# A reordered VectorE chain, a second buffer of turned probabilities and later media loads in a cross-attention kernel

**Trace summary.** How to read it: one execution, slowest core, us unless ns; L and a number is a source line. 1 busy time by engine, 2 the same in 40 slices (tenths; PEclk the granted TensorE clock), 3 DMA queues, 4 the chain that set the end, 5 groups by cost and what they waited for, 6 DMA issues and landing times. The chain is left out here.

```text
span 1223.0 us, 23909 instructions
## 1 busy us (share of the span) xinstructions
PE 1084.6 (89%) x9332; PEld 759.5 (62%) x9332; DVE 793.0 (65%) x1661; ACT 548.9 (45%) x728; POOL 417.4 (34%) x739
## 2 busy tenths in 40 slices
PE   4459989899899898898998998869998899998998
PEld 2235666676676675775866866644446667775665
DVE  5453793894965956947948946176778773567382
ACT  5132362453353534523624533144456664566372
POOL 3432172581672654634726813000021121011010
PEclk9879989999999999899998999989999999999999
DMA  6251145345254353362453433232387771647341
GB/s 228 69 164 59 36 113 170 91 117 163 73 141 144 96 175 107 88 202 61 114 174 91 116 91 83 62 153 70 138 310 277 277 271 44 239 152 273 130 140 37
DMA packets 75223, 169.35 MB, mean 138 GB/s; under 512 B 20510, under 2 KB 40990, under 8 KB 65886
## 3 DMA queue, kind: packets, MB, share of 16 engines
q1 hardware_dynamic: 43216, 113.71, 27.0%
q0 software_dynamic: 18672, 28.10, 8.7%
q10 hardware_dynamic: 13214, 25.88, 6.6%
HBM read 110.45 MB, written 1.05 MB: 91 GB/s over the span
## 5 line engine op out<-in xcount | busy, mean ns | idle before, releaser
L740 PE MATMUL p_u<-probs_t,media_slots 128*128 128x256 f16 (+1 forms) x832 | 236.1, 284 | 48.1 <-DMA probs_t<-residual 27.9
L742 PE MATMUL p_u<-probs_t,media_slots 128*128 128x256 f16 (+1 forms) x832 | 236.4, 284 | 0.0
L741 PE MATMUL p_u<-probs_t,media_slots 128*128 128x256 f16 (+1 forms) x832 | 235.8, 283 | 0.0
L230 POOL DMA_DIRECT2D probs_t<-residual x256 | 126.0, 500 | 307.5 <-DVE residual L598 269.3
L740 PE MATMUL p_sim<-media_cols,q_keyspace 128*128 128x384 f16 (+3 forms) x640 | 185.8, 301 | 17.9 <-DMA media_cols<-probs 17.9
L1205 DVE SCALAR_TENSOR_TENSOR weights_split<-w_f,weights_split 128x512 f16<-128x512 f32 x288 | 178.6, 689 | 22.0 <-ACT weights_split L1102 21.5
L741 PE MATMUL p_sim<-media_cols,q_keyspace 128*128 128x384 f16 (+3 forms) x640 | 185.7, 302 | 0.0
L742 PE MATMUL p_sim<-media_cols,q_keyspace 128*128 128x384 f16 (+3 forms) x640 | 182.9, 300 | 0.0
L567 DVE CUSTOM_DVE_ANT_0 probs<-p_sim,mask_bias 128x384 f32<-128x384 f32 (+2 forms) x128 | 73.1, 571 | 133.5 <-PE p_sim L742 124.5
L1102 ACT ACTIVATE weights_split<-w_f 128x2048 f16<-128x2048 f32 x72 | 135.2, 1899 | 20.9 <-DMA w_f<-w 11.8
L365 ACT ACTIVATE probs<-probs,minus_row_max 128x1696 f32<-128x1696 f32 x32 | 54.7, 1709 | 184.0 <-DVE minus_row_max L576 184.0
(11 more groups left out here) (259 smaller groups left out, 2265.4 us busy)
## 6 DMA issues: line engine op xcount, KB each, us to landing
w_f<-w SPq DMA_DIRECT2D x72, 1024.0 KB, 5.5
media_slots<-ctx ACTq DMA_DIRECT2D x5, 3072.0 KB, 12.1
probs_t<-residual SPq DMA_DIRECT2D x256, 56.0 KB, 2.4
probs_t<-residual POOLq DMA_DIRECT2D x256, 56.0 KB, 2.1
media_cols<-probs SPq DMA_DIRECT2D x192, 48.0 KB, 2.3
media_cols<-probs POOLq DMA_DIRECT2D x160, 48.0 KB, 1.9
media_slots<-ctx SPq DMA_DIRECT2D x3, 1024.0 KB, 14.5
media_cols<-probs_pairs SPq DMA_DIRECT2D x64, 48.0 KB, 2.2
```

The costliest lines, as they stand in the source:

```text
L230: queue.dma_start(pT[t // 2][Q * c:Q * c + Q, t % 2, a, :, :], pturn[Q * a:Q * a + Q, c, :, :]).then_inc(ready[t], ONE_DMA)
L740: pe.matmul(out_, lhs[0], rhs[0], start=first, stop=False)
L741: pe.matmul(out_, lhs[0], rhs[1], start=False, stop=False)
L742: return pe.matmul(out_, lhs[1], rhs[0], start=False, stop=last)
```

**Starting point.**

| what | value |
|---|---|
| median of three runs | 1231.3 us (1227.04 to 1231.81) |
| the profiled execution, its span | 1224.8 us, 1223.0 us |
| PE busy | 1084.6 us (89%) |
| DVE busy | 793.0 us (65%) |
| ACT busy | 548.9 us (45%) |
| POOL busy | 417.4 us (34%) |
| loads of media by ScalarE, 3072 KB each | 12.1 us from issue to landing (median) |

**Task.**

```python
x = layernorm(x, gamma_media, beta_media)            # media: (8, 1601, 512)
latents = layernorm(latents, gamma_lat, beta_lat)    # (8, 64, 512)
kv = jnp.concatenate((x, latents * kv_gate), axis=1)
q = (latents @ Wq).reshape(b, n, HEADS, DIM_HEAD)
k = (kv @ Wk).reshape(b, f + n, HEADS, DIM_HEAD)
v = (kv @ Wv).reshape(b, f + n, HEADS, DIM_HEAD)
sim = jnp.einsum('bqhd,bkhd->bhqk', q * SCALE, k)
...
sim = jnp.where(valid_full[:, None, None, :], sim, NEG_INF)
attn = jax.nn.softmax(sim, axis=-1)
out = jnp.einsum('bhqk,bkhd->bqhd', attn, v).reshape(b, n, HEADS * DIM_HEAD)
return out @ Wout
```

**Patch.** DVE takes all four chunks of a block's scores, and its row maximum, before it splits and turns the block ahead of it; the statistics of the next media are spread over all four blocks; the low half of u comes ahead of the splitting of media tiles. Turned probabilities get a second buffer, for which small tensors are laid into unused parts of others. On GpSimd the queries of the next batch come ahead of the sends of probabilities, and at the start they go block by block. PE forms the next q_keyspace ahead of the first `attend`. ScalarE issues the loads of the next media, in two parts with a semaphore each, only after the last media group of the running batch has landed. The last media tile is loaded and multiplied in its full 128 rows (it was 96). At the start, some work on latents and weights moves between ScalarE and DVE (not shown).

```diff
-    KP = FULL * P + REM32
+    KP = MT * P
 ...
-    PARTS = [range(0, 6), range(6, 13)]
+    HALF = 6
+    PARTS = [range(0, 5), range(5, 13)]
 ...
-        pturn = xres[:].rearrange("p t d -> p (t d)")[:, 0:KT * P].rearrange("p (c k j) -> p c k j", c=NB, k=KT)
+        pturn2 = sb("probs_turned", [P, KT * P], F32)
+        pturn = [a.rearrange("p (c k j) -> p c k j", c=NB, k=KT) for a in (xres[:].rearrange("p t d -> p (t d)")[:, 0:KT * P], pturn2[:])]
 ...
-            for g in range(2):
-                send_media(pool, s_xu, 0, g, UPPER)
-            pool.wait_ge(s_lpl, NT)
-            queries(0)
+            for t in range(NT):
+                pool.wait_ge(s_lpl, t + 1)
+                queries(0, slice(t, t + 1))
+                if t % 2 == 1:
+                    send_media(pool, s_xu, 0, t // 2, UPPER)
             for g in range(2, len(GROUPS)):
                 send_media(pool, s_xu, 0, g, UPPER)
             for b in range(B):
+                if b < B - 1:
+                    if b > 0:
+                        pool.wait_ge(s_sim, NC * NT * b)
+                    queries(b + 1, slice(0, NT))
                 send_probs(pool, s_pu, b, 0, UPPER)
-                if b < B - 1:
-                    pool.wait_ge(s_sf, NC * NT * b + NC)
-                    queries(b + 1)
                 send_probs(pool, s_pu, b, 1, UPPER)
-                send_probs(pool, s_pu, b, 2, UPPER)
                 if b < B - 1:
                     media_rstd(b + 1, 0)
-                    media_rstd(b + 1, 1)
+                send_probs(pool, s_pu, b, 2, UPPER)
                 send_probs(pool, s_pu, b, 3, UPPER)
                 if b < B - 1:
+                    media_rstd(b + 1, 1)
                     pool.wait_ge(s_sim, NC * NT * (b + 1))
                     for g in range(len(GROUPS)):
                         send_media(pool, s_xu, b + 1, g, UPPER)
 ...
                     u_hi(b - 1, 1, 1)
                     act.wait_ge(s_u, 4 * b)
                 if not last:
+                    if b > 0:
+                        act.wait_ge(s_xt[-1], TURN * (b + 1))
+                        act.wait_ge(s_xu[-1], TURN * (b + 1))
                     load_media(b + 1)
                     act.wait_ge(s_mf, b + 1)
 ...
+                else:
+                    mask_bias(b + 1)
                 probs_hi(b, 3)
                 if not last:
-                    for k in range(0, 3):
-                        media_hi(b + 1, k)
+                    media_hi(b + 1, 0)
+                    media_hi(b + 1, 1)
                     for dt in range(DT):
                         q_hi(b + 1, dt)
-                    for k in range(3, 5):
-                        media_hi(b + 1, k)
                 u_hi(b, 0, 0)
                 if not last:
-                    for k in range(5, 7):
+                    for k in range(2, 5):
                         media_hi(b + 1, k)
-                    mask_bias(b + 1)
                 u_hi(b, 0, 1)
 ...
             def media_stats(b, ks):
-                if 0 in ks and b > 0:
-                    loads = sum(len(runs(i)) + (1 if i < B - 1 else 2) for i in range(1, b + 1) if i % 2 == b % 2)
-                    dve.wait_ge(s_x[b % 2], 16 * loads)
                 for k in ks:
-                    if b == 0 and (k % 4 == 0):
+                    if b == 0 and k % 4 == 0:
                         dve.wait_ge(s_x0[k // 4], 16)
-                    n = rows(k)
-                    dve.bn_stats(stats[0:n, k, :], slots[0:n, row_slot(b, k), :]).then_inc(s_st, 1)
+                    if b > 0 and k in (0, HALF):
+                        dve.wait_ge(s_x[k // HALF], 16 * loads(b, k // HALF))
+                    dve.bn_stats(stats[:, k, :], slots[:, row_slot(b, k), :]).then_inc(s_st, 1)
 ...
             def probs_lo(b, t):
                 dve.wait_ge(s_ph, NT * b + t + 1)
-                split_lo(pack16[:, 0:KP, 0], probs[:, t % 2, 0:KP], pack16[:, 0:KP, 1], rinv[:, t:t + 1])
-                for i in range(2):
-                    at = slice(LAT + i * NQ, LAT + (i + 1) * NQ)
-                    last = split_lo(pack16[:, at, 0], probs[:, t % 2, KP:KEYS], pack16[:, at, 1], rinv[:, t:t + 1])
-                last.then_inc(s_pl, 1)
+                split_lo(pack16[:, 0:KEYS, 0], probs[:, t % 2, :], pack16[:, 0:KEYS, 1], rinv[:, t:t + 1])
+                split_lo(pack16[:, KEYS:KEYS + NQ, 0], probs[:, t % 2, KP:KEYS], pack16[:, KEYS:KEYS + NQ, 1], rinv[:, t:t + 1]).then_inc(s_pl, 1)
 
             def turn_probs(b, t):
                 n = NT * b + t
                 dve.wait_ge(s_pl, n + 1)
-                if n > 0:
-                    dve.wait_ge(s_pt[(t - 1) % NT], TURN * (b + 1 if t > 0 else b))
-                    dve.wait_ge(s_pu[(t - 1) % NT], TURN * (b + 1 if t > 0 else b))
-                dve.transpose(pturn.rearrange("p c k j -> p k c j"), pack[:]).then_inc(s_tp, 1)
+                if n > 1:
+                    dve.wait_ge(s_pt[(t - 2) % NT], TURN * (b + 1 if t > 1 else b))
+                    dve.wait_ge(s_pu[(t - 2) % NT], TURN * (b + 1 if t > 1 else b))
+                dve.transpose(pturn[t % 2].rearrange("p c k j -> p k c j"), pack[:]).then_inc(s_tp, 1)
 ...
-            AHEAD = ((), (), (range(0, 1), range(1, 2)), (range(2, 4), range(4, 6)))
+
+            AHEAD = (range(0, 2), range(2, 3), range(3, 5), range(5, 6))
             for b in range(B):
                 last = b == B - 1
-                chunk_max(b, 0, 0)
-                if b > 0:
-                    u_lo(b - 1, 1, 1)
-                for c in range(1, NC):
-                    chunk_max(b, 0, c)
-                row_max(b, 0)
-                if b > 0:
-                    heads_lo(b - 1, 1)
-                for t in range(1, NT):
+                for t in range(NT):
                     if b == 0 and t == 2:
                         latent_values()
+                    if t > 1:
+                        row_scale(b, t - 1)
+                    if t == 0 and b > 0:
+                        u_lo(b - 1, 1, 1)
                     chunk_max(b, t, 0)
-                    row_scale(b, t - 1)
-                    chunk_max(b, t, 1)
-                    if not last and t > 1:
-                        media_stats(b + 1, AHEAD[t][0])
-                    probs_lo(b, t - 1)
-                    chunk_max(b, t, 2)
-                    turn_probs(b, t - 1)
-                    chunk_max(b, t, 3)
+                    if t == 1:
+                        row_scale(b, 0)
+                    for c in range(1, NC):
+                        chunk_max(b, t, c)
                     row_max(b, t)
-                    if not last and t > 1:
-                        media_stats(b + 1, AHEAD[t][1])
+                    if t == 0 and b > 0:
+                        heads_lo(b - 1, 1)
+                    if t == 3 and not last:
+                        media_var(b + 1, 0)
+                    if t > 0:
+                        probs_lo(b, t - 1)
+                        turn_probs(b, t - 1)
+                    if not last:
+                        media_stats(b + 1, AHEAD[t])
                     if b == 0 and t == 2:
                         wv_lo()
-                if not last:
-                    media_var(b + 1, 0)
-                    media_stats(b + 1, range(6, 8))
                 row_scale(b, 3)
                 if last:
                     dve.wait_ge(s_woh, 2)
                         split_lo(wo[1][:, dt, :], wo_f[:, dt, :], wo[0][:, dt, :], WEIGHT_SCALE)
                     split_lo(gw[1][:], gw_f, gw[0][:], WEIGHT_SCALE).then_inc(s_wol, 1)
                 else:
-                    media_stats(b + 1, range(8, MT))
-                    media_var(b + 1, 1)
+                    media_stats(b + 1, range(6, 10))
                 probs_lo(b, 3)
                 turn_probs(b, 3)
-                if not last:
-                    prepare(b + 1, range(0, 5))
                 u_lo(b, 0, 0)
                 if not last:
-                    prepare(b + 1, range(5, 6))
+                    media_stats(b + 1, range(10, MT))
+                    media_var(b + 1, 1)
+                    prepare(b + 1, range(0, 3))
                 u_lo(b, 0, 1)
                 if not last:
-                    prepare(b + 1, range(6, 9))
+                    prepare(b + 1, range(3, 9))
                     for dt in range(DT):
                         q_lo(b + 1, dt)
                     prepare(b + 1, range(9, MT))
 ...
-                def keys(o, ks, blocks):
-                    for dt in range(DT):
-                        ins = product(psim[c][:, o:o + len(ks) * blocks * Q], [qp[:, h, dt, t * P:(t + 1) * P] for h in range(2)],
-                                      [xT16[:, 0:blocks, ks[0]:ks[-1] + 1, dt, :, 1 - h].rearrange("p a k j -> p k a j") for h in range(2)],
-                                      dt == 0, dt == DT - 1)
-                    return ins
-
-                if c < NC - 1:
-                    last = keys(0, TILES[c], NB)
-                else:
```

(94 more changed lines are left out.)

92 lines of the change are left out of this document (32 added, 60 removed).

**Predicted.** TensorE was taken to bound the kernel. Seven batches times (2.6 + 1.6 + 2.5) give 47 us, plus 5 at the start, minus 4 for scores: 48 us saved, so 1183 us, range 1158 to 1220.

**Effect.** Run time went down by 6.0%.

The changed kernel takes 1157.3 us (median of 4 runs, 1151.7 to 1160.0) against 1230.1 us before: a ratio of 0.9404 (95% interval 0.9364 to 0.9445), 72.9 us less. The profiled executions differ by 65.0 us in span (1223.0 to 1158.0 us).

A forecast was written before the change was run, and what follows sets the result against it.

The forecast's parts named there:

- TensorE bounds the batch, and its gaps are what can be won: TensorE, busy 78.47 of 85 us per batch: winnable are its 6.5 us idle and the slow stretches behind the gaps.
- q_keyspace fills the first gap and saves its slow clock, 4.2 us per batch: TensorE's 3.14 us wait for turned probabilities: next batch's q_keyspace fills 2.6 us, and 1.6 us of slow matmuls go.
- u's low half right behind the last turn closes the second gap, 2.5 us per batch: TensorE's wait for u's low half: DVE makes it before, not behind, five media tiles of 1.45 us, saving 2.5 us per batch.
- DVE keeps the same work, its media tiles end only a little earlier, and that limits the gain: DVE in each batch: unchanged work, media tiles ending only a little earlier than before, limiting the gain; no size given.
- Late loads as the strongest way to lose: Media loads, 12.1 us each, start late; DVE stands in media_stats; if that holds the chain 8 us per batch, about 1240 us.
- Score blocks 0.12 us dearer, 4 us in all: Last score tile loses short matmuls but gains 32 columns: about 0.12 us more in each of 32 score blocks, 4 us.
- A start 5 us shorter: At the start, splitting the queries cuts about a third of the 15.8 us wait on GpSimd, 5 us.

**Why the time fell further than predicted.**

The main cause of the gain is that TensorE, which bounds a batch, hardly waits in it any more: in a window of one batch it is busy for 76.1 of 76.8 us at full clock, where it was busy for 79.7 of 86.3 us at a mean clock of 0.96. In the profiled executions, by TensorE's timeline from one batch's first scores to the next's, seven batches gain 59.7 us together (8.5 each), the last batch 1.5 and the start 9.5, and the second half gives back 5.7: 65.0 us. Between the medians it is 72.9 us (1230.1 to 1157.3).

No one edit does it. Each part alone undone costs 53.6 us (DVE's order in a score block), 37.9 (u's low half early), 34.6 (late loads), 22.6 (q_keyspace ahead of the first attend) and 11.3 (second buffer). That is 160 us in sum, over twice the gain, so the parts lean on each other. Shown outright is one such pair: q_keyspace in front pays only with DVE's new order. No run takes the edits of the start apart.

The prediction was 1183 us, 1158 to 1220, and the measured time lies just below that range. Step by step:

- **TensorE bounds the batch, and its gaps are what can be won.** Right.
- **q_keyspace fills the first gap and saves its slow clock, 4.2 us per batch.** The gap is filled, with a somewhat smaller gain in the finished kernel: put back, it cost 22.6 us, 3.2 per batch. Its condition was missed. q_keyspace needs the four score banks, and the claim held only that its queries are early enough. With DVE's old order in the score blocks it stalled for 3.9 and 1.1 us inside q_keyspace, and the same move turned into a loss of 13.9 us (1197.0 us without it, 1210.9 with it). With q_keyspace first and u's low half early, but nothing else, the old kernel became 10.4 us slower. TensorE works its products off in program order here: with the stall in q_keyspace, the first attend started only behind its last product, at 483.77 us. So the page TensorE: Matmul & The Clock Gate of the Trainium skill, in the section Part 3: Packing small matmuls, calls matmuls "strict FIFO, no reordering"; the traces agree.
- **u's low half right behind the last turn closes the second gap, 2.5 us per batch.** The mechanism was right, the term mis-sized, in two ways. The slow clock was counted behind the first gap and, without a reason, at nothing behind this one: the first attend after it took 5.88 us instead of 4.3 in one batch, and 9.8 us more than at full clock over seven batches. And the 20.2 us of waits came in seven batches, 2.9 each, not 2.5. Put back, u's low half cost 37.9 us, 5.4 per batch.
- **DVE keeps the same work, its media tiles end only a little earlier, and that limits the gain.** This step failed. DVE's work is the same (62.4 and 61.8 us per batch), but its tiles were not the limit. The limit was their sends, which bring the turned tiles to where TensorE reads them as media columns, where these ran beside the loads of the next media. In one batch of the kernel before, the last tile left DVE at 443.01 us, the loads were issued at 449.52, SyncE's sends from 446 us on took 3.8 us in the median and the last one 7.4, and TensorE waited for the tile's group until 459.48. After the change the last tile left DVE 0.2 us ahead of the batch's scores; the sends landed in about 2 us each, the tile's group within 7.9, and TensorE did not wait for it. With only the loads early again the last tile left DVE at the same point, but sends took 4.4 to 6.5 us in the median, the group was in use 13.3 us after the tile, and the kernel took 1191.8 us, 34.6 more. The sum gave the late loads no gain, and left out the waits for media columns in the batches of the kernel before, 0.55 to 1.84 us in five of them, 5.0 us in all.
- **Late loads as the strongest way to lose.** The loads do hold DVE up in the statistics, 1.7 us in one batch and 13.0 us in all, not 8 us per batch, and in that batch TensorE's only wait is another one, 0.69 us for turned probabilities. Nearly half of the gain hangs on the late loads: without them the kernel takes 34.6 us more.
- **Score blocks 0.12 us dearer, 4 us in all.** Right in kind: 8.45 to 8.62 us per block, some 5 us over 32.
- **A start 5 us shorter.** Too small: TensorE resumes scores after its first wait for media columns at 79.17 instead of 88.67 us, 9.5 us; the wait for the queries fell from 15.8 to 12.1 us, and the one for media columns from 12.9 to 8.9. Which of the start's edits brought how much is not shown.

The sum forecast 48 us; in the profiled executions the first half became 70.7 us shorter, 22.7 more. What the sum lacked is, from the trace of the kernel before, 9.8 us of slow clock behind the second gap, 5.0 of waits for media columns and 2.7 of the wait for u, and 4.5 more at the start: 22.0 us. This is a rough account: q_keyspace's smaller gain and the dearer scores go against it, the last batch's 1.5 us goes with it. Without the late loads the waits for media columns would not have gone but grown, to 23.8 us in eight waits.

The sends' slowing fits a rule of the Trainium skill, in the page DMA: Bandwidth & Descriptors, section Queues, rings and completion order: each DMA engine takes turns between the queues that have work for it, packet by packet. The trace agrees in effect, 2 us against 4.4 to 6.5 us beside the loads; it does not show the turns themselves.

**What to carry to other kernels.**

When one engine bounds a loop, list all its waits in one iteration and the slow clock behind each, and remove them together: a piece of work moved into a gap helped here only where the buffers it writes were free by then, and otherwise made everything behind it wait. Look for small transfers that an engine is about to need and that run beside bulk loads which nobody needs yet; here, holding the bulk loads back a few microseconds was worth 34.6 us. Price parts of a joint change by undoing them one at a time, and do not add the prices up.

**What the runs showed of the hardware that was not expected.**

In the kernel before, a gap of about 3 us cost TensorE about half as much again, at times nearly as much again: behind it matmuls of 256 columns started 0.21 us apart instead of 0.11 for some 3 us, its lower clock of 1.2 GHz against 2.4. Behind gaps of 2.9 to 4.1 us the slow clock cost 1.5 to 2.8 us each time; of five gaps of 1.7 to 2.1 us only one, of 1.93 us, had it behind it. It does not always come: with q_keyspace put back behind the first attend, two of seven gaps of 3.3 to 4.2 us, one of 3.33 and one of 3.36 us, had none behind them. The granted clock of a batch was 0.96; after the change, without such gaps, it is 1.00. With the loads early again, bulk loads of 1.5 MB slowed sends of 48 KB from 2 to as much as 6.5 us in the median, and were themselves slowed from 6.8 to 9.7 us.

The untouched second half took 439.1 us at a granted clock of 0.96 in the profiled execution after, and 433.4 us at 0.98 before. The two rows below show its length and its clock. It goes with the kernel and not with one execution: it took 432.9 us with only two moves put into the kernel before, and 435.9 to 439.5 us in the seven profiles of the changed kernel with one or two parts undone. Why stays open.

```profile
789.60:1223.00 433.40, 394.58 (x3788) 261.05 (x3788) 273.19 (x520) 229.92 (x247) 52.79 (x95) 0.98 0.49 178
```

```profile
718.90:1158.00 439.10, 400.24 (x3788) 263.92 (x3788) 272.88 (x520) 229.82 (x247) 52.87 (x95) 0.96 0.48 176
```
